# 73 runs of sorted edges, a new order of work around the segment maxima, and the first expert group's routing ahead of the rest

**Profile.** One profiled execution on the slowest core, in us unless ns is written; L12 is line 12 of the kernel. 1 busy time (PEld: TensorE's weight loads), 2 busy tenths in 40 slices (PEclk: granted clock), 3 DMA queues, 4 the chain that ended last, 5 costly groups with the idle time before them and its releaser, 6 DMA issues.

```text
span 735.9 us, 9609 instructions
## 1 busy us (share of the span) xinstructions
PE 699.2 (95%) x3313; PEld 547.5 (74%) x3313; DVE 502.1 (68%) x693; ACT 384.2 (52%) x502; POOL 217.0 (29%) x338
## 2 busy tenths in 40 slices
PE   3999999899989899999998999999999999999998
PEld 3877877686555556577877888888888888888886
DVE  5998697598999999658887535645346554456453
ACT  4855789767756545747554433543424534345440
POOL 4073268798886885600500000000000000000000
PEclk9999999999999999999999999999999999999999
DMA  8975332432000005508556366444664545654411
GB/s 293 383 273 213 115 114 75 156 123 106 1 1 1 0 2 194 218 1 326 174 186 216 127 228 227 131 182 151 221 228 158 180 149 197 228 188 154 176 52 58
DMA packets 55179, 114.22 MB, mean 155 GB/s; under 512 B 2245, under 2 KB 35397, under 8 KB 55146
## 3 DMA queue, kind: packets, MB, share of 16 engines
q1 hardware_dynamic: 54538, 112.95, 43.1%
q0 software_dynamic: 160, 0.66, 0.3%
q10 hardware_dynamic: 448, 0.20, 0.1%
HBM read 112.74 MB, written 1.05 MB: 155 GB/s over the span
## 4 chain that ended last, share of the span: by engine, by line
PE 59%; POOL 14%; DVE 11%; ACT 8%; issue 6%; DMA 2%; DVEq 0%; SPq 0%; ACTq 0%; POOLq 0%
PE ps L1368 17%; PE ps L1370 17%; PE ps L1369 17%; POOL peak L556 5%; POOL pen L561 4%; POOL oh_src L558 4%; DVE wlo L858 3%; PE ps L1337 2%; ACT chunk_col L677 2%; ACT oh_dst L771 2%; PE ps L1602 2%; ACT chunk_gap L672 1%; ACT whi L614 1%; POOL wlo L567 1%; DVE ps L1046 1%
## 5 line engine op out<-in xcount | busy, mean ns | idle before, releaser
L858 DVE TENSOR_TENSOR wlo<-raw,whi 128x2048 fp32r<-128x2048 f32 x99 | 224.7, 2292 | 64.0 <-ACT whi L614 63.2
L614 ACT ACTIVATE whi<-raw 128x2048 fp32r<-128x2048 f32 x104 | 196.3, 1911 | 87.6 <-PE ps L1370 66.4
L1368 PE MATMUL ps<-whi,nT 128*128 128x512 f32 x392 | 158.3, 404 | 0.2 <-ACT act_g L814 0.2
L1370 PE MATMUL ps<-wlo,nT 128*128 128x512 f32 x392 | 154.4, 394 | 0.0
L1369 PE MATMUL ps<-whi,nT 128*128 128x512 f32 x392 | 154.0, 393 | 0.0
L1046 DVE SCALAR_TENSOR_TENSOR ps<-ps,xt 128x1024 f32<-128x1024 f32 x80 | 97.2, 1227 | 1.9 <-PE ps L1394 1.0
L1368 PE MATMUL ps<-whi,gT_hi 128*128 128x512 f32 x240 | 93.5, 390 | 1.7 <-issue 1.7
L1370 PE MATMUL ps<-wlo,gT_hi 128*128 128x512 f32 x240 | 93.5, 389 | 0.0
L1369 PE MATMUL ps<-whi,gT_lo 128*128 128x512 f32 x240 | 93.4, 389 | 0.0
L1301 DVE TENSOR_TENSOR gw<-act_g,route 128x512 f32<-128x512 f32 x32 | 20.7, 689 | 105.2 <-ACT act_g L822 105.1
L1368 PEld LDWEIGHTS ps<-whi,nT 128*128 128x128 f32 x392 | 74.5, 190 | 18.8 <-issue 3.6
(11 more groups left out here) (270 smaller groups left out, 922.8 us busy)
## 6 DMA issues: line engine op xcount, KB each, us to landing
raw<-n_L_ffn_values_down_dram SPq DMA_DIRECT2D x16, 2048.0 KB, 8.3
raw<-in_L_ffn_values_up_dram SPq DMA_DIRECT2D x16, 2048.0 KB, 7.4
raw<-in_L_gnn_W_hh_dram SPq DMA_DIRECT2D x8, 1024.0 KB, 6.8
raw<-in_L_gnn_W_oo_dram SPq DMA_DIRECT2D x8, 1024.0 KB, 6.4
raw<-in_L_gnn_W_ho_dram SPq DMA_DIRECT2D x8, 1024.0 KB, 4.8
raw<-in_L_gnn_W_hn_dram SPq DMA_DIRECT2D x8, 1024.0 KB, 4.9
raw<-in_L_gnn_W_on_dram SPq DMA_DIRECT2D x8, 1024.0 KB, 5.2
xt<-in_x_dram SPq DMA_DIRECT2D x4, 512.0 KB, 7.0
```

The lines of the kernel that those rows point to most:

```text
L614: nc.scalar.activation(half(whi, s, j, down), half(raw, s, j, down), ACT.Copy)\
L858: nc.vector.tensor_tensor(half(wlo, s, j, down), half(raw, s, j, down), half(whi, s, j, down).bitcast(F32), ALU.subtract)\
L1368: nc.tensor.matmul(o, a_hi, b_hi, start=start, stop=False)
L1370: return nc.tensor.matmul(o, a_hi, b_lo, start=False, stop=stop)
```

**Timings so far.**

| | before |
|---|---|
| median of 3 runs | 738.42 us (738.08 to 739.32) |
| the profiled execution | 737.6 us, of which its span 735.9 |
| TensorE busy | 699.2 us, 95% |
| VectorE busy | 502.1 us, 68% |
| ScalarE busy | 384.2 us, 52% |
| GpSimd busy | 217.0 us, 29% |
| mean granted clock of TensorE | 0.993 of full |

**Task.**

```python
feat = jnp.concatenate([n_f[edge_src], n_f[edge_dst]], axis=1)
e_f = relu(feat @ W + b)            # three weights: edges 0-127, 128-767, 768-8191
logit = (e_f @ W_a + b_a)[:, 0]
m = segment_max(logit, edge_dst)
ex = exp(logit - m[edge_dst])
alpha = ex / segment_sum(ex, edge_dst)[edge_dst]
z_f = segment_sum(alpha[:, None] * n_f[edge_src], edge_dst)
x = x + relu(concat([n_f, z_f]) @ W_n + b_n)   # W_hn for nodes 0-63, W_on for the rest
vals, idx = top_k(h @ keys.T, 4)    # 256 experts, h = layernorm(x) @ hasher_w.T
x = x + scale * sum_k softmax(vals)_k * (silu(x_n @ values_down[idx_k]) @ values_up[idx_k])
```

**Modification.** It has these parts. The window loops of TensorE and VectorE run over `MOST` = 73 windows (7424 edges in 16 buckets never need 74), and VectorE sets the last column of `logit` to 0. GpSimd makes three of its six `head_src`, then waits for `segrows_ready` as well and makes the half unit, then the other three. L1178 and L1179 become one operation with the sign turned, which the exponential's scale turns back. ScalarE makes 56 windows' one-hots instead of 64, with its two high halves of unit 15 behind windows 32 and 48. VectorE makes one window part and one head tile ahead of unit 14's half. TensorE takes units 12 and 13 in quarters (`both_slice`), one ahead of the transposes and one ahead of the 74 small matmuls. In the experts, VectorE makes the half unit of group 1 ahead of the similarities, writes 16 columns of `route`, weighs group 0, does what its up-projection needs, and writes the other 240 columns; TensorE calls `turn_group(0)` at chunk 4.

```diff
--- before.py
+++ after.py
@@ -53,6 +53,7 @@
...
 WN = JT + NBK
+MOST = WN - 1
 COLS = HEAD + WN
@@ -70,7 +71,7 @@
...
 PART = 16
-ACT_WINDOWS = 64
+ACT_WINDOWS = 56
 HELD = 5
@@ -567,15 +568,20 @@
...
-            pool.wait_ge(seg_done, COLS)
+            pool.wait_ge(seg_done, HEAD + MOST)
             nc.gpsimd.memset(ones[:], 1.0).then_inc(pool_chain, 1)
-            for i in range(HEAD):
+            def head_source(i):
                 nc.gpsimd.tensor_scalar(head_src[:, i, :], iota16[:], idx_col[:, 0, i:i + 1], None,
...
+            for i in range(3):
+                head_source(i)
             pool.wait_ge(hi_ready[0], 15)
+            pool.wait_ge(segrows_ready, 1)
             nc.gpsimd.tensor_tensor(half(wlo, 0, 0), half(raw, 0, 0), half(whi, 0, 0).bitcast(F32), ALU.subtract)\
                 .then_inc(lo_ready[0], 1)
+            for i in range(3, HEAD):
+                head_source(i)
@@ -761,7 +767,7 @@
...
             act.wait_ge(diff_ready, 1)
-            nc.scalar.activation(ex[:], peak[:], ACT.Exp).then_inc(ex_ready, 1)
+            nc.scalar.activation(ex[:], peak[:], ACT.Exp, scale=-1.0).then_inc(ex_ready, 1)
             act.wait_ge(ex_ready, 1)
@@ -772,11 +778,11 @@
...
             act.wait_ge(exhi_ready, 1)
-            window_destinations(0, 24)
+            window_destinations(0, 32)
             hi(1, 7, parts=(0,))
-            window_destinations(24, 44)
+            window_destinations(32, 48)
             hi(1, 7, parts=(1,))
-            window_destinations(44, ACT_WINDOWS)
+            window_destinations(48, ACT_WINDOWS)
@@ -1118,10 +1124,11 @@
...
+            link(nc.vector.memset(logit[:, COLS - 1:COLS], 0.0))
             dve.wait_ge(windows_ready, 1)
...
             at, due = {}, 0
-            for w in range(WN):
+            for w in range(MOST):
                 if w in POOL_TURN.values():
@@ -1134,8 +1141,8 @@
...
                 at[w] = columns[w % REGS]
-            window_peak(WN - 1, at[WN - 1])
-            dve.wait_ge(seg_done, COLS)
+            window_peak(MOST - 1, at[MOST - 1])
+            dve.wait_ge(seg_done, HEAD + MOST)
             link(nc.vector.tensor_scalar(logit[:], logit[:], ba_b[:, 0:1], None, ALU.add))
@@ -1175,8 +1182,8 @@
...
-            link(nc.vector.tensor_scalar(peak[:], peak[:], ba_b[:, 0:1], None, ALU.add))
-            nc.vector.tensor_tensor(peak[:], logit[:], peak[:], ALU.subtract).then_inc(diff_ready, 1)
+            nc.vector.scalar_tensor_tensor(out=peak[:], in0=peak[:], scalar=ba_b[:, 0:1], in1=logit[:],
+                                           op0=ALU.add, op1=ALU.subtract).then_inc(diff_ready, 1)
             dve.wait_ge(ex_ready, 2)
@@ -1205,15 +1212,15 @@
...
             head_destination(1)
+            window_destinations(1)
+            head_destination(2)
             dve.wait_ge(lo_ready[0], 15)
             lo(0, 7, parts=(1,))
-            window_destinations(1)
-            head_destination(2)
             head_destination(3)
...
             head_destination(4)
+            window_destinations(3)
             lo(1, 7, parts=(0,))
-            window_destinations(3)
             window_destinations(4)
@@ -1268,6 +1275,7 @@
...
             nc.vector.tensor_copy(hT_sb[:], bank(1)[0:2 * PD, 0:N]).then_inc(hT_copied, 1)
+            lo(1, SLOT_W, down=True, parts=(1,))
             dve.wait_ge(sim_done, 1)
@@ -1278,19 +1286,22 @@
...
             last.then_inc(top_ready, 1)
-            lo(1, SLOT_W, down=True, parts=(1,))
             dve.wait_ge(top_ready, 1)
...
                 link(nc.vector.tensor_scalar(tope[:, t, 0:TOPK], tope[:, t, 0:TOPK], tsum[:, t, 1:2], None, ALU.mult))
-                link(nc.vector.tensor_scalar(route[:, t, :], iota[:], topf[:, t, 0:1], tope[:, t, 0:1],
-                                             ALU.is_equal, ALU.mult))
-                for k in range(1, TOPK):
-                    link(nc.vector.tensor_scalar(rtmp[:, t, :], iota[:], topf[:, t, k:k + 1], tope[:, t, k:k + 1],
+
+            def routes(cols):
+
+                for t in range(NT):
+                    link(nc.vector.tensor_scalar(route[:, t, cols], iota[:, cols], topf[:, t, 0:1], tope[:, t, 0:1],
                                                  ALU.is_equal, ALU.mult))
-                    link(nc.vector.tensor_tensor(route[:, t, :], route[:, t, :], rtmp[:, t, :], ALU.add))
+                    for k in range(1, TOPK):
+                        link(nc.vector.tensor_scalar(rtmp[:, t, cols], iota[:, cols], topf[:, t, k:k + 1],
+                                                     tope[:, t, k:k + 1], ALU.is_equal, ALU.mult))
+                        link(nc.vector.tensor_tensor(route[:, t, cols], route[:, t, cols], rtmp[:, t, cols], ALU.add))
@@ -1308,9 +1319,16 @@
...
+            routes(slice(0, GX))
             weigh(0)
-            lo(0, SLOT_W + 1)
-            with dve.Fori(1, NG - 1) as g:
+            lo(0, SLOT_W + 1, parts=(0,))
+            gT_lo_part(0)
+            lo(0, SLOT_W + 1, parts=(1,))
+            routes(slice(GX, XP))
+            weigh(1)
+            lo(1, SLOT_W + 1, down=True)
+            lo(0, SLOT_W + 2)
+            with dve.Fori(2, NG - 1) as g:
                 gT_lo_part(g - 1)
@@ -1573,7 +1591,7 @@
...
                 pe.wait_ge(onehot_ready, i + 1)
-                for w in (2 * i, 2 * i + 1):
+                for w in range(2 * i, min(2 * i + 2, MOST)):
                     if w % REGS == 0:
@@ -1591,18 +1609,25 @@
...
+            def both_slice(first_bank, aT, at, u, k, start=False, stop=False):
+
+                s, c = u % 2, 4 * (u % 2) + k
+                if k % 2 == 0:
+                    unit_ready(u, k // 2)
+                for g in range(2):
+                    for n, w in enumerate((w_hi, w_lo)):
+                        last = nc.tensor.matmul(bank(first_bank + g), aT[:, c, at:at + P],
+                                                w[s][:, c % 4, g * HALF:(g + 1) * HALF],
+                                                start=start and c == 4 * s and n == 0,
+                                                stop=stop and c == C - 1 and n == 1)
+                return last
+
             def both_parts(first_bank, aT, at, u, start=False, stop=False, parts=(0, 1), consume=True):
...
                 for j in parts:
-                    unit_ready(u, j)
-                    for c in (4 * s + 2 * j, 4 * s + 2 * j + 1):
-                        for g in range(2):
-                            for n, w in enumerate((w_hi, w_lo)):
-                                last = nc.tensor.matmul(bank(first_bank + g), aT[:, c, at:at + P],
-                                                        w[s][:, c % 4, g * HALF:(g + 1) * HALF],
-                                                        start=start and c == 4 * s and n == 0,
-                                                        stop=stop and c == C - 1 and n == 1)
+                    for k in (2 * j, 2 * j + 1):
+                        last = both_slice(first_bank, aT, at, u, k, start, stop)
                     if consume:
@@ -1625,22 +1650,25 @@
...
             node_bias(0, 3, NH, start=False)
-            pe.wait_ge(seg_done, COLS)
+            both_slice(0, nT, 0, 12, 2)
+            pe.wait_ge(seg_done, HEAD + MOST)
             for b in range(4):
...
             last.then_inc(seg_turned, 1)
-            both_parts(0, nT, 0, 12, parts=(1,))
+            both_slice(0, nT, 0, 12, 3).then_inc(used[0], 1)
             pe.wait_ge(pool_chain, 3)
...
                              start=True, stop=True).then_inc(seg_spread, 1)
+            both_slice(0, nT, 0, 13, 0)
             pe.wait_ge(segrows_ready, 1)
...
             last.then_inc(blocks_peaked, 1)
-            both_parts(0, nT, 0, 13)
+            both_slice(0, nT, 0, 13, 1).then_inc(used[1], 1)
+            both_parts(0, nT, 0, 13, parts=(1,))
             node_bias(2, 4)
@@ -1667,7 +1695,7 @@
...
                 columns = window_values(3, n, 6 * N + 6 * NH)
-                for w in range(n * REGS, min((n + 1) * REGS, WN)):
+                for w in range(n * REGS, min((n + 1) * REGS, MOST)):
                     nc.tensor.matmul(bank(4, 4)[0:NH, bass.ds(columns[w % REGS], 2 * NH)], oh_src[:, w, :],
@@ -1725,7 +1753,7 @@
...
                         pe.wait_ge(lo_ready[1], 2 * g + (2 * (SLOT_W - 1) + c // 4 + 1))
-                    if within and c == C - 2:
+                    if within and c == C // 2:
                         within()
...
                         if second and (c, t) == (0, 1):
```

**Estimate beforehand.** TensorE was taken to bound the kernel behind the first expert groups, so only its idle time counted. Maxima 2.9 + routing 2.4 = 5.3 us off 737.6 gave 732.3, as median 733.1, range 731.6 to 735.4.

**Outcome.** Faster: a run takes 0.76% less time than it did.

The changed kernel takes 732.45 us in the median of 4 runs (730.88 to 734.85), the kernel before, run beside it, 738.87 (4 runs, 738.08 to 740.14): a ratio of 0.9924 [0.9905, 0.9943], 5.6 us of the 738.87 (the two medians by themselves are 6.4 us apart). The forecast was 733.1 in 731.6 to 735.4, faster. The profiled execution is the longest of the four: 734.85, with a span of 732.9 and a mean clock of 0.992.

The account below looks back on a forecast made before the run.

Parts of the forecast that it names:

- 73 runs: Sorted-edge loop: one gather, dot and peak go, so VectorE frees the maxima 1.35 us sooner.
- Joined operation held to the half unit's end: Maxima's chain on VectorE: it waits for GpSimd's half unit and ends at 285.0 against 288.10, 3.1 us sooner.
- Rival B: Maxima's chain: the joined operation is not held by GpSimd; 0.4 better, 732.7 us; chance 0.15.
- rival C: Maxima's chain: GpSimd's one-hots hold it twice, the maxima give 1.3, total 3.7, 734.7 us; chance 0.12.
- 56th one-hot sets group 6: Pair groups: ScalarE's 56th one-hot still decides when TensorE's group 6 starts, 2.9 us sooner.
- Group 7 no longer waits for ScalarE: Pair groups on TensorE: group 7 follows group 6 by TensorE's own step of 1.9; gain 0.
- rival G: TensorE's clock stays at 1.2 GHz through unit 13 and the pair stage; 2.8 slower, 741.2 us; chance 0.03.
- The new order: ScalarE's new order of one-hots and half units removes TensorE waits ahead of group 5, where time is spare: 0.
- Routing, 2.4: Start of the experts: TensorE's stops of 0.47 and 1.72 go, 2.5 less 0.1, so 2.4 us.
- Rival D: Routing: narrow operations cost as much as wide ones, gain 2.9 + 0.8 = 3.7, 734.7 us; chance 0.08.
- Rival E: Maxima's part does not act, pair groups follow something other than ScalarE; only 2.4, 736.0 us; chance 0.03.
- F: C, D and more together: the time stays within 0.2% of the kernel before; chance 0.05.

Follow-up runs that it names:

- half unit at once: Changed kernel without GpSimd's wait for the split maxima, three head one-hots still ahead of its half unit; one execution, 738.11 us.
- the second trace of the same kernel: The changed kernel measured again without an edit; 733.43 us, ratio 0.9938 to the kernel before.
- the half unit behind 56: Changed kernel with ScalarE's second half unit behind its 56th one-hot, not the 48th; 730.47 us, again 731.55, without quarter units 731.98.
- half unit in its old place: Changed kernel with GpSimd's half unit behind all six head one-hots, without the wait for the split maxima; one execution, 734.79 us.
- the run of this part alone: Kernel before with only the changed routing put in; 735.85 us, ratio 0.9966 to the kernel before.
- the maxima's part alone: Changed kernel with the routing of the kernel before; 735.33 us, ratio 0.9968 to the kernel before.
- 73 runs alone: Kernel before with 73 window runs instead of 74 and nothing else of the change; 738.0 us, ratio 0.9978.
- the kernel with two operations: Changed kernel with the addition of b_a and the subtraction as two operations instead of the joined one; one execution, 731.53 us.

**Why the prediction was right, and where it was not.**

The direction and the time came out as forecast (733.1; 732.45), and both parts have about the sizes that were given them. One sign that the prediction had named for being wrong did show, a low clock beyond 290 (305 to 312), and one term failed with it. Step by step:

- *73 runs:* right. Alone they shift the chain whole; 1.6 us measured, with 1.35 well inside the interval.
- *Quarter ahead of the transposes gives back 0.45, reduction 0.9 sooner:* right. The reduction starts 1.59 behind the last maximum instead of 1.20, 0.39 of the run given back.
- *Quarter ahead of the small matmuls, 0.6 sooner:* right, 0.62 (282.11 - 277.53 = 4.58 against 3.85, less than the 1.35 of the run).
- *Joined operation held to the half unit's end, 3.1 sooner:* right, 3.25. The changed kernel shows it ending 0.10 behind the half unit, and the eight other traces in which it stands ready before that end likewise (0.09 to 0.11), with lengths of 0.47 to 1.61; where the half unit was long done it took 0.30 (half unit at once). Rival B fell. The Trainium skill, SBUF — State Buffer, section Who interferes with whom, has a VectorE instruction with two SBUF inputs blocked by GpSimd's earlier one; the 4.46 us of a 4-column subtraction beside the half unit agree. Beside GpSimd's operations with one tensor input this case shows no such full hold: both 640-column operations of the changed kernel took 0.81 (300.81 and 301.54) within GpSimd's normalisation (295.10 to 305.84), so the 1.65 of the earlier trace rows was not the evidence that the prediction took it for; the 2.65 of the earlier trace rows was.
- *One-hots 2.9 sooner, 0.2 lost at the copy:* the right mechanism, a little better: 1.88 + 1.35 = 3.2. The copy beside the three head one-hots took 0.22 instead of 0.20; rival C fell.
- *56th one-hot sets group 6, 2.9 sooner:* right, 3.3, by the wait that ScalarE ends.
- *"Group 7 no longer waits for ScalarE, but it follows group 6 by TensorE's own 1.9 ... : 0":* this term failed. It followed by 2.73 and group 8 by 2.57, at the low clock. The text had the condition ("If that cover went, by a low clock, it would cost its length") and rival G had the mechanism, but laid it into unit 13 and the first pair groups, after the small matmuls, where the clock is now 1.00. It came behind the wait ahead of group 6 and took 1.66 of the 3.3 in the profiled execution. It differs by execution: from group 6 to the ones matmul it is 11.21 there, 11.63 in the second trace of the same kernel, 9.86, 10.11 and 10.04 in three kernels with the same wait of 1.6, and 9.41 in a fourth, whose clock stayed at 1.00; without the wait 9.34, 9.32 and 9.32. So 0.1 to 2.3 us. (The four executions of the result, 734.85, 732.98, 731.92 and 730.88, have mean clocks of 0.992, 0.995, 0.995 and 0.998.) That the total held all the same is in part luck. By the ones matmul and with the 1.35 of the run, the maxima's part gained 1.65, 1.22 and 2.95 us in the three traces that have it, where 2.9 was said with 1.3 as its lower bound; the step at group 6 came out 0.4 better than said, and the routing 0.1 to 0.2 better. In time the part measured 2.4, in an interval of 0.8 to 3.8. By the Trainium skill, TensorE: Matmul & The Clock Gate, section What's actually happening, the clock is halved by how busy the engine was. Here six of the seven traces in which TensorE waits 1.26 to 1.66 ahead of group 5 or 6 are low behind it and the three with the half unit behind 56, which have no wait, are not; that fits, but the seventh (half unit in its old place) shows that the same wait needn't bring it.
- *"The new order ... removes waits of TensorE ahead of group 5, where TensorE now has time to spare: 0":* half right. There is no wait ahead of group 5 any more, but one of 1.62 stands ahead of group 6. The wait as such was in the forecast (it is the 56th one-hot that sets group 6); that it was worth taking away was missed: group 6 comes 1.7 us sooner without it, and the low clock goes too.
- *Routing, 2.4:* right; 2.59 in the trace, 2.5 in the run of this part alone. Operations of 16 columns step by 0.33 and 0.21, against 0.27 assumed for both; from the scalings (376.52) to the weighing 4.44, said 4.3. Rival D fell. Both stops are gone, at the forecast places. Rival E fell with the maxima's part alone, F and G with the time. G's price of a low matmul, 0.23 more, was near: the step is 0.43 instead of 0.23, 0.20 more.

What is not settled: why the same wait brings a low clock in some executions and not in others, and by itself whether it is the wait that brings it. No run here varies that alone.

**What to carry to other kernels.**

When a chain gets shorter, look again at what each engine does between its items in the new order: the half units on ScalarE stood where the longer chain had left room for them; with the shorter one TensorE stood 1.62 us for one of them, and moving it was worth 2.2 to 4.0 us of trace. Price a wait of TensorE ahead of short matmuls by its length and by what the granted clock does behind it; here a low stretch was free where ScalarE had to be waited for afterwards, and full price where not. And before shortening an operation that takes many times its neighbours' time, see what ends with it: here the half unit's place was worth 1.5 us and the joining 0.4.

**What the runs showed of the hardware that was not expected.**

- After 1.62 us of idle time TensorE's granted clock was 0.58 of full from 305 to 313, with 512-column matmuls at a step of 0.43 instead of 0.23; after 1.66 us in another kernel it stayed at 1.00. Idle times of 1.26 to 1.66 at this place were followed by a low stretch in six traces of seven.
- GpSimd's two-input half unit (4.54 us) held VectorE's 4-column two-input subtraction for 4.46, and in the kernels before and with 73 runs alone an 80-column addition with one tensor input (`tensor_scalar`) for 2.65 and 2.70, to the half unit's end. GpSimd's one-input head one-hots (0.91 each) did not hold so: VectorE's two-input split of the exponentials (80 columns) took 0.45 within one of them in the changed kernel and 0.24 within one in the kernel with two operations, the same as where none ran.
- With 16 columns, VectorE's operation with two scalars and two operators takes 0.29 and the plain addition 0.17, while with 240 columns both take 0.40 to 0.41.
